# A new order of the middle part of a Mamba and expert layer on eight cores

**Trace summary.** One profiled execution on the slowest core, in us unless ns is written; L12 is line 12 of the kernel. 1 busy time (PEld: TensorE's weight loads), 2 busy tenths in 40 slices (PEclk: granted clock), 3 DMA queues, 4 the chain that ended last, 5 costly groups with the idle time before them and its releaser, 6 DMA issues.

```text
span 308.0 us, 6416 instructions; the slowest of 8 cores (303.5 to 308.0 us)
## 1 busy us (share of the span) xinstructions
PE 281.6 (91%) x2412; PEld 176.7 (57%) x2412; DVE 223.0 (72%) x457; ACT 208.8 (68%) x391; POOL 163.7 (53%) x186
## 2 busy tenths in 40 slices
PE   0678878988979999999999999999999999999995
PEld 0535776453344555454544455787776766466884
DVE  2579639975994867787979855888896387975453
ACT  1438635399999885997998564868996689970000
POOL 1348512039979872895985767567653630640300
PEclk9959657968999999999999999999999999999999
DMA  6999700200301241010280324031110010000001
GB/s 182 300 338 319 250 10 2 71 0 4 106 31 36 68 138 36 3 34 25 30 313 14 71 58 151 3 104 37 36 36 20 21 36 2 0 0 0 2 0 69
DMA packets 11473, 22.79 MB, mean 74 GB/s; under 512 B 1721, under 2 KB 6249, under 8 KB 10930
## 3 DMA queue, kind: packets, MB, share of 16 engines
q1 hardware_dynamic: 11442, 22.38, 23.4%
HBM read 21.30 MB, written 1.07 MB: 73 GB/s over the span
## 4 chain that ended last, share of the span: by engine, by line
PE 71%; DVE 12%; POOL 4%; issue 4%; DMA 4%; ACT 2%; SPq 1%; DVEq 0%; ACTq 0%; POOLq 0%
PE bank L711 12%; PE bank L713 12%; PE bank L712 12%; PE bank L1120 9%; PE bank L979 5%; DMA xbc<-w_x 4%; PE bank L964 3%; PE bank L902 3%; PE bank L916 3%; PE bank L926 3%; PE bank L809 2%; DVE arena L1711 2%; DVE arena L1763 1%; POOL gu_l L1396 1%; PE bank L1103 1%
## 5 line engine op out<-in xcount | busy, mean ns | idle before, releaser
L1120 PE MATMUL bank<-gu_l,xbc 128*128 128x256 f32 x128 | 28.2, 380 | 0.0
L711 PE MATMUL bank<-xh,gu_h 128*128 128x512 f16 (+1 forms) x68 | 25.8, 380 | 1.0 <-DVE arena L1711 0.6
L1120 PEld LDWEIGHTS bank<-gu_l,xbc 128*128 128x128 f32 x128 | 24.2, 190 | 4.1 <-DVE wd_l L1975 0.8
L713 PE MATMUL bank<-xh,gu_l 128*128 128x512 f16 (+1 forms) x68 | 25.8, 379 | 0.0
L712 PE MATMUL bank<-xl,gu_h 128*128 128x512 f16 (+1 forms) x68 | 25.8, 379 | 0.0
L1944 DVE SCALAR_TENSOR_TENSOR xbc<-xbc,parm,bank 128x128 f32<-128x128 f32 x64 | 17.9, 341 | 9.3 <-PE bank L979 9.3
L1975 DVE SCALAR_TENSOR_TENSOR wd_l<-bank,gv,wd_l 128x256 f32<-128x256 f32 x32 | 14.0, 480 | 13.7 <-PE bank L1120 12.9
L1180 ACT ACTIVATE late<-bank,late 128x512 f32<-128x512 f32 x23 | 17.9, 778 | 6.7 <-issue 4.0
L1464 POOL TENSOR_TENSOR arena<-arena 128x512 f32<-128x512 f32 x15 | 19.1, 1273 | 5.5 <-DVE arena L1711 3.8
L1711 DVE SCALAR_TENSOR_TENSOR arena<-bank,late,arena 128x510 f32<-128x510 f32 x29 | 21.4, 739 | 0.0
L1314 ACT ACTIVATE arena<-bank,da 128x128 f32<-128x128 f32 x64 | 17.5, 387 | 5.5 <-PE bank L916 5.4
(11 more groups left out here) (283 smaller groups left out, 822.6 us busy)
## 6 DMA issues: line engine op xcount, KB each, us to landing
xbc<-w_x SPq DMA_DIRECT2D x4, 640.0 KB, 9.5
xbc<-w_down SPq DMA_DIRECT2D x4, 544.0 KB, 8.5
gu_h<-w_z SPq DMA_DIRECT2D x4, 512.0 KB, 5.0
gu_l<-w_out SPq DMA_DIRECT2D x4, 512.0 KB, 5.0
arena<-c_rows SPq DMA_DIRECT2D x32, 64.0 KB, 2.0
arena<-w_rows SPq DMA_DIRECT2D x5, 256.0 KB, 3.9
xbc<-w_gu SPq DMA_DIRECT2D x1, 1152.0 KB, 22.2
arena<-x SPq DMA_DIRECT2D x2, 512.0 KB, 8.4
```

The costliest lines, as they stand in the source:

```text
L711: mm(o, wh, rh, start=start, stop=False)
L713: return mm(o, wl, rh, start=False, stop=stop)
L1120: last = mm(b[:, j * D:(j + 1) * D], xbc[:, n, span(2 * k + j)], wo[:, n, :], start=n == 2 * g, stop=n == 2 * g + 1)
```

**Old kernel.**

| what | value |
|---|---|
| median of 3 runs | 309.89 us (309.15 to 310.39) |
| the profiled execution's own time | 309.83 us |
| its span, slowest core (core 3) | 308.0 us |
| spans of the cores | 303.5 to 308.0 us |
| mean granted clock, core 3, core 0, core 6 | 0.950, 0.959, 0.983 |
| busy: TensorE, VectorE, ScalarE, GpSimd | 281.6, 223.0, 208.8, 163.7 us |

**Computes.**

```python
def _layernorm(x, axis=-1, eps=1e-05): ...

# the mixer, B, L, D = 4, 1024, 256; H, P, G, S = 32, 64, 8, 32 heads, width, groups, state
zxbcdt = (xn @ W_in + b_in) * mup_vector
z, xBC, dt = split(zxbcdt)                       # 2048, 2560, 32 columns
xBC = silu(causal_depthwise_conv(xBC, conv_w, taps=4) + conv_b)
x, Bm, Cm = split(xBC)
dt = softplus(dt + dt_bias)
a = exp(dt * -exp(A_log))
db = dt[..., None, None] * x[..., None] * Bh[:, :, :, None, :]
states = associative_scan(combine, (a, db), axis=1)[1]
y = einsum('blhps,blhs->blhp', states, Ch) + D_param[None, None, :, None] * x
y = y.reshape(Bb, Ll, D_SSM) * silu(z)
y = rmsnorm_by_group(y) * norm_w
mixer = y @ W_out + b_out

# the experts: 8 of width 176, the best 2 of each token, and a shared one of width 704
combine = top2 of softmax(xn @ W_router.T)
shared = (silu_and_mul(xn @ Ws_gate_up) @ Ws_down) * sigmoid(xn @ W_sgate.T)
gu = einsum('th,ehi->eti', xn, We_gate_up)
eo = einsum('eti,eih->eth', silu_and_mul(gu), We_down)
experts = shared + einsum('eth,te->th', eo, combine)

xn = _layernorm(x)
return x + mixer + experts
```

**Modification.** The list MAIN is given in another order. It holds the same 256 entries; no engine gets a step more or less. The order differs nearly all along the list. The start of it, old and new:

```diff
 MAIN = [
-    ("high", (WX, 1)), ("norms", WX), ("high", (WX, 2)), ("own stats", 0), ("feed", 0), ("gram part", 0),
-    ("high", (WX, 3)), ("feed", 1), ("gram part", 1), ("low", (WX, 1)), ("gram part", 2), ("conv", 0), ("tokens", 1),
-    ("gram", WGU), ("silu", 0), ("exp", 0), ("low", (WX, 2)), ("silu", 1), ("own norm", 0), ("conv", 1), ("small", 0),
-    ("low", (WX, 3)), ("add", 0), ("norms", WGU), ("take small", 0), ("add", 1), ("scale", WGU), ("route", 0),
-    ("high", (WGU, 0)), ("small", 1), ("turn", 0), ("spread", WGU), ("route", 1), ("turn", 1), ("largest", WGU),
-    ("gram", WDOWN), ("route", 2), ("comb", 0), ("tokens low", 1), ("experts", 0), ("low", (WGU, 0)), ("experts", 1),
-    ("feed", 2), ("split", (WGU, 1)), ("norms", WDOWN), ("tail", 0), ("split", (WGU, 2)), ("take comb", 0), ("dt", 0),
-    ("dt", 1), ("inner", 0), ("split low", (WGU, 1)), ("hidden high", 0), ("dt", 2), ("feed", 3), ("hidden low", 0),
-    ("spread", WDOWN), ("hidden high", 1), ("inner", 1), ("two banks", 0), ("weigh h", 0), ("weigh h", 1),
-    ("take tail", 0), ("feed", 4), ("conv", 2), ("add", 2), ("largest", WDOWN), ("experts", 2), ("silu", 2),
-    ("tail decay", 0), ("experts", 3), ("conv", 3), ("scale", WDOWN), ("split", (WDOWN, 0)), ("split low", (WGU, 2)),
-    ("feed", 5), ("silu", 3), ("conv", 4), ("inner", 2), ("weigh h", 2), ("experts", 4), ("states", 1), ("add", 3),
-    ("hidden low", 1), ("split low", (WDOWN, 0)), ("hidden low", 2), ("weigh b", 0), ("down", 0), ("inner", 3),
...
+    ("high", (WX, 1)), ("high", (WX, 2)), ("add", 0), ("norms", WX), ("feed", 0), ("gram part", 0), ("feed", 1),
+    ("high", (WX, 3)), ("gram part", 1), ("own stats", 0), ("gram part", 2), ("low", (WX, 1)), ("add", 1),
+    ("tokens", 1), ("exp", 0), ("conv", 0), ("silu", 0), ("own norm", 0), ("conv", 1), ("low", (WX, 2)),
+    ("gram", WGU), ("norms", WGU), ("take small", 0), ("small", 0), ("low", (WX, 3)), ("scale", WGU), ("silu", 1),
+    ("high", (WGU, 0)), ("largest", WGU), ("small", 1), ("spread", WGU), ("turn", 0), ("turn", 1), ("gram", WDOWN),
+    ("route", 0), ("route", 1), ("route", 2), ("comb", 0), ("tokens low", 1), ("experts", 0), ("low", (WGU, 0)),
+    ("experts", 1), ("norms", WDOWN), ("feed", 2), ("split", (WGU, 1)), ("tail", 0), ("dt", 0), ("split", (WGU, 2)),
+    ("take comb", 0), ("split low", (WGU, 1)), ("inner", 0), ("hidden high", 0), ("dt", 1), ("add", 2),
+    ("hidden low", 0), ("feed", 3), ("dt", 2), ("two banks", 0), ("spread", WDOWN), ("inner", 1), ("weigh h", 0),
+    ("hidden high", 1), ("weigh h", 1), ("take tail", 0), ("largest", WDOWN), ("split low", (WGU, 2)),
+    ("tail decay", 0), ("feed", 4), ("experts", 2), ("experts", 3), ("silu", 2), ("split", (WDOWN, 0)), ("add", 3),
+    ("hidden low", 1), ("conv", 2), ("conv", 3), ("experts", 4), ("scale", WDOWN), ("conv", 4),
+    ("split low", (WDOWN, 0)), ("add", 4), ("feed", 5), ("inner", 2), ("hidden high", 2), ("weigh h", 2),
+    ("experts", 5), ("down", 0), ("split", (WDOWN, 1)), ("weigh b", 0), ("hidden low", 2), ("hidden high", 3),
...
```

More of the change, by code:

```diff
@@ L138 @@
-    ("tail decay", 0), ("experts", 3), ("conv", 3), ("scale", WDOWN), ("split", (WDOWN, 0)), ("split low", (WGU, 2)),
-    ("feed", 5), ("silu", 3), ("conv", 4), ("inner", 2), ("weigh h", 2), ("experts", 4), ("states", 1), ("add", 3),
-    ("hidden low", 1), ("split low", (WDOWN, 0)), ("hidden low", 2), ("weigh b", 0), ("down", 0), ("inner", 3),
-    ("weigh h", 3), ("conv", 5), ("hidden high", 2), ("split", (WDOWN, 1)), ("hidden high", 3), ("down", 1),
-    ("split", (WDOWN, 2)), ("turn", 2), ("inner", 4), ("experts", 5), ("hidden high", 4), ("states", 2), ("add", 4),
@@ L143 @@
[L143 to L162, removed]
@@ L163 @@
-    ("hidden high", 14), ("own add", 9), ("own conv", 9), ("take cum", 0), ("down", 11), ("inner", 15),
-    ("own silu", 8), ("weigh h", 15), ("inner", 16), ("own silu", 9), ("down", 12), ("hidden low", 13),
-    ("experts", 15), ("hidden high", 15), ("experts", 16), ("hidden low", 14), ("weigh h", 16), ("hidden low", 15),
+    ("high", (WX, 1)), ("high", (WX, 2)), ("add", 0), ("norms", WX), ("feed", 0), ("gram part", 0), ("feed", 1),
+    ("high", (WX, 3)), ("gram part", 1), ("own stats", 0), ("gram part", 2), ("low", (WX, 1)), ("add", 1),
@@ new lines @@
+    ("split low", (WDOWN, 0)), ("add", 4), ("feed", 5), ("inner", 2), ("hidden high", 2), ("weigh h", 2),
+    ("experts", 5), ("down", 0), ("split", (WDOWN, 1)), ("weigh b", 0), ("hidden low", 2), ("hidden high", 3),
+    ("states", 1), ("turn", 2), ("feed", 6), ("hidden low", 3), ("inner", 3), ("conv", 5), ("silu", 3),
+    ("weigh h", 3), ("down", 1), ("inner", 4), ("hidden high", 4), ("inner", 5), ("weigh h", 4), ("conv", 6),
+    ("experts", 6), ("add", 5), ("hidden low", 4), ("inner", 6), ("states", 2), ("split", (WDOWN, 2)), ("turn", 3),
@@ new lines @@
+    ("silu", 4), ("feed", 7), ("weigh h", 5), ("states", 3), ("down", 2), ("conv", 7), ("high", (WDOWN, 3)),
+    ("experts", 7), ("add", 6), ("high", (WGU, 3)), ("weigh h", 6), ("hidden high", 5), ("turn", 4),
+    ("low", (WDOWN, 3)), ("split low", (WDOWN, 1)), ("silu", 5), ("add", 7), ("down", 3), ("hidden high", 6),
+    ("hidden low", 5), ("inner", 7), ("down", 4), ("states", 4), ("split low", (WDOWN, 2)), ("turn", 5), ("silu", 6),
+    ("down", 5), ("scale out", 0), ("hidden low", 6), ("states", 5), ("turn", 6), ("feed", 8), ("low", (WGU, 3)),
@@ new lines @@
+    ("conv", 8), ("silu", 7), ("down", 6), ("weigh h", 7), ("own", 0), ("silu", 8), ("own conv", 0), ("experts", 8),
+    ("inner", 8), ("weigh h", 8), ("add", 8), ("states", 6), ("turn", 7), ("own", 1), ("edges", 0), ("own conv", 1),
+    ("states", 7), ("hidden high", 7), ("own conv", 2), ("own", 2), ("experts", 9), ("down", 7), ("inner", 9),
+    ("scale out", 1), ("weigh h", 9), ("own silu", 0), ("own silu", 1), ("hidden high", 8), ("own add", 0),
+    ("hidden low", 7), ("turn", 8), ("own conv", 3), ("own", 3), ("inner", 10), ("hidden high", 9), ("experts", 10),
@@ new lines @@
+    ("own", 4), ("weigh h", 10), ("states", 8), ("own conv", 4), ("hidden high", 10), ("own", 5), ("own silu", 2),
+    ("own conv", 5), ("experts", 11), ("own", 6), ("own add", 1), ("own silu", 3), ("down", 8), ("own", 7),
+    ("sums", 0), ("three banks", 0), ("own silu", 4), ("own silu", 5), ("down", 9), ("hidden low", 8), ("inner", 11),
+    ("hidden high", 11), ("own silu", 6), ("state", 0), ("own conv", 6), ("own add", 2), ("experts", 12),
+    ("experts", 13), ("hidden high", 12), ("hidden low", 9), ("own", 8), ("own add", 3), ("experts", 14),
@@ new lines @@
+    ("weigh h", 11), ("own silu", 7), ("own", 9), ("own conv", 7), ("scale out", 2), ("take sums", 0), ("down", 10),
+    ("hidden high", 13), ("inner", 12), ("down", 11), ("weigh h", 12), ("inner", 13), ("weigh h", 13),
+    ("own conv", 8), ("inner", 14), ("weigh h", 14), ("hidden low", 10), ("down", 12), ("own add", 4), ("own add", 5),
+    ("own conv", 9), ("own add", 6), ("own silu", 8), ("take cum", 0), ("inner", 15), ("cum", 0), ("hidden high", 14),
+    ("hidden low", 11), ("own add", 7), ("weigh h", 15), ("own silu", 9), ("inner", 16), ("hidden low", 12),
@@ L166 @@
+    ("own add", 8), ("experts", 15), ("own add", 9), ("hidden high", 15), ("hidden low", 13), ("hidden low", 14),
+    ("experts", 16), ("hidden low", 15), ("weigh h", 16),
 ]
```

**Outcome.** Faster: a run takes 1.4% less time than it did.

The new order took 305.56 us (305.06 to 305.78) against 309.75 us (309.00 to 310.39): a ratio of 0.9864 with a 95% interval from 0.9837 to 0.9890, 4.2 us faster. Ratios here are taken over executions in the fast state alone, since in some executions the cores of one die run at a lower clock, and so they differ a little from the quotient of two medians.

What follows compares the result with a forecast made beforehand. TensorE was taken to bound the kernel from about 80 us, leaving gains only before. Terms of -1.5, -3.5, +1.5, 0 and +1.0 summed to -2.5 us, giving 307.4 us, range 304.3 to 311.2.

Steps and rivals of the forecast that it cites:

- The transposes start 1.5 us earlier: Before the token transposes: a low part of w_x no longer stands between conv 0 and the normalisation; -1.5 us.
- The small products at full clock, 3.5 us less: 32 small fp32 products: shorter waits ahead keep the clock up, 6.99 us becomes some 3.5; -3.5 us.
- 1.5 us lost by the third low part of w_x behind the small results: VectorE, ahead of scale and routing: this low part leaves idle time for the first expert block's path; +1.5 us.
- The spread before the turns, and both SiLUs behind the exponential's table load, at no cost: Spread precedes turns, which wait for both SiLUs: a hole of some 4 us at an already low clock; 0.
- 1.0 us lost by the tail's table load ahead of feed 4: ScalarE near 78 us: tail's exponential with 1.28 us load precedes feed 4, TensorE waits up to 1.5 us longer; +1.0.
- The rest of the order can hardly gain: From about 80 us: TensorE, busy 184.38 of 185 us between 95 and 280, leaves a new order hardly any gain.
- the full-clock cores as the floor: Cores that already hold the full clock gain little and set the floor for the time; no size given.

Runs made afterwards that it cites:

- the kernel with only the rest of the order new: Kernel before with the new order only from "take tail" on, the start in the old order: 309.40 us against 310.42, ratio 0.9977.
- the new start with the old rest: Kernel before with the new order only up to "take tail" (about 66 us), the rest in the old order: 308.55 us against 310.42.
- the two entries alone: Kernel before with two VectorE entries moved: second low part of w_x behind conv 1, third behind "take small"; 308.96 us against 310.42, ratio 0.9973.

**Why the prediction was right, and where its terms were off.**

The main cause of the measured 4.2 us is the granted clock of TensorE in one short stretch, on the cores that end last; it is worth about 3 us of them. In the old order TensorE waited 1.79 us for the normalised tokens, then 0.73 us between the two groups of transposes. Behind the second group stands a short Gram matrix (18 bf16 matmuls), and then the 32 small fp32 products. On two of the eight cores of the profiled execution the granted clock was 0.50, the 1.2 GHz level, from the Gram matrix on: it took 2.00 us and the small products 6.99. On two others (cores 5 and 7) the clock fell at about the same place but came back within the small products: 2.13 us, then 3.97 and 4.28 us. On the last four it stayed up there: 1.2 us, then 3.71 to 3.93. The result of the small products opens the path to the expert blocks, so the two slowest cores stayed behind to the end, and the slowest core is what is timed. In the new order the first wait is 0.42 us, the Gram matrix takes 1.2 us and the products 3.71 to 3.83 us on all cores, and the cores end within 1.1 us of each other. The Gram matrix and the small products on core 3, then on core 5, of the kernel before:

```profile
33.43 2.00 PE L763 MATMUL bank<-xbc 128*128 128x128 bf16 x18
35.23 6.99 PE L749 MATMUL bank<-wsm,arena 128*128 128x41 f32 x32
```

```profile
34.48 2.13 PE L763 MATMUL bank<-xbc 128*128 128x128 bf16 x18
36.41 3.97 PE L749 MATMUL bank<-wsm,arena 128*128 128x41 f32 x32
```

It was shown from both sides. The old order with idle matmuls in the waits, every step in its place, took 307.47 us against 310.42, 0.9915 of the kernel before (0.9889 to 0.9941). The new order with the second low part of w_x put back ahead of the normalisation was at 1.0009 (0.9974 to 1.0044).

The second reading is of the step that releases the first expert block. It waits for the first low part of w_gu, which VectorE makes (L1603 before, L1604 after). The kernel before on core 3, then the kernel after on core 0:

```profile
50.79 2.35 DVE L1603 SCALAR_TENSOR_TENSOR gu_l<-xbc,up_s,gu_h 128x2048 f16<-128x2048 f32 x1
53.39 0.38 PE L711 MATMUL bank<-xh,gu_h 128*128 128x512 f16 x1 [0.42 <-DVE gu_l L1603]
```

```profile
47.40 2.35 DVE L1604 SCALAR_TENSOR_TENSOR gu_l<-xbc,up_s,gu_h 128x2048 f16<-128x2048 f32 x1
50.00 0.38 PE L712 MATMUL bank<-xh,gu_h 128*128 128x512 f16 x1 [0.17 <-issue]
```

In both the first expert matmul starts 0.25 us after the low part ends; in the kernel after this holds on all eight cores. From the end of the small products to that matmul it took 11.1 to 11.4 us before and 12.6 us after.

Point by point:

- **The transposes start 1.5 us earlier: right.** Measured 1.4 us, on the slowest cores against the Gram matmuls that precede them. But the old order with filled waits, with nothing earlier, reached the tail's matmuls at 58.6 to 60.5 us, against 58.8 to 59.7 us of the new order: what the earlier start won, the moved low part of w_x took back (next but one).
- **The small products at full clock, 3.5 us less: right in kind, a little too small.** 6.99 us became 3.76, 3.2 us less, and the Gram matrix ahead of them, which the forecast left out, went from 2.00 to 1.19. From the start of the transposes to the end of the small products it took 10.67 us before and 6.66 us after, 4.0 us less.
- **1.5 us lost by the third low part of w_x behind the small results: right.** From the end of the small products to the first expert block it took 1.4 us more (11.2 and 12.6 us on the slowest cores). Two kernels bear it out. With only the two low parts moved, ScalarE and TensorE in their old order, it took 12.6 to 13.3 us. With this low part alone put back into the new order it took 11.3 to 12.4 us.
- **The spread before the turns, and both SiLUs behind the exponential's table load, at no cost: right as long as the low part stands where it does.** TensorE waits 4.16 us for the SiLUs, then does 2.82 and 1.06 us of turns and 3.66 us of Gram matrix, and reaches the comb step at 49.22 us, 1.7 us later behind the small products than before. Yet this chain alone would have let the first expert block begin 0.2 to 1.1 us earlier than it did (the start of the comb step and 0.44 us, its length where nothing else is waited for), so it cost nothing. It sets the time once the low part is out of the way: that is why putting it back won less than 1.4 us. The Trainium skill, "ScalarE: Activation LUTs", section "What ACT_TABLE_LOAD costs", gives about 1283 ns for the load and another 1380 ns to drain; the trace agrees with the first (1.28 us) and shows no second, since the SiLUs start 1.30 us after the load began.
- **1.0 us lost by the tail's table load ahead of feed 4: wrong, the step that failed.** TensorE's wait there was 0.58 us before (at 78.47 us) and 0.59 us after (at 75.09 us). The load was where it was feared, but the scale of w_down kept VectorE until 73.5 us, and ScalarE had given the block for the next convolution at 73.4 us all the same.
- **The rest of the order can hardly gain: wrong too.** From the tail to the scan the cores took 129.0 to 129.2 us before (one 130.7) and 127.7 us after, 1.4 us less, where the forecast had nothing; the kernel with only the rest of the order new had 127.6 to 127.8 us. TensorE's idle time between 80 and 180 us was 1.78 us (15 - 13.39 and 85 - 84.83) and is 0.79 us (15 - 14.21). A wait of 1.1 us for the weighted B and one of 0.5 us ahead of a turn are gone, and one of 0.8 us is new. The rest of the 1.4 us is not idle time: TensorE was also busy 0.4 us less (125.95 and 125.54 us). Of it 0.6 us was lost again from the scan to the end.

Put together, slowest core against slowest core: -1.4 for the transposes, -4.0 for the clock, +1.4 for the low part, and +0.6 because this core already stood 0.6 us later ahead of the transposes (28.68 and 29.25 us), are -3.4 at the first expert block (53.39 and 50.00 us) and -3.3 at the tail. Then come 0 for the tail's table load, -1.4 up to the scan and +0.6 behind it, with rounding -4.2. The forecast had -3.5, +1.0 and 0. The start's sum came so near by luck in part: the 0.5 us that the clock gave beyond its term stands against the 0.6 us of this core's later begin. The 1.7 us by which the whole forecast fell short are the loss that did not come and the later gain, less what the scan took back.

The forecast named the full-clock cores as the floor: they "gain little". They gained 1 us, which fits the 1.4 us of the later order less what the scan took back.

The Trainium skill, "TensorE: Matmul & The Clock Gate", Part 1, says that the clock has two states, 1.2 and 2.4 GHz, and that the same kernel shows different counts of slow matmuls from run to run, since the monitor's phase is free. The traces agree: the products take 6.99 or about 3.7 us, with others at 3.9 to 4.3 where the clock changes inside them, and which cores take 6.99 differs between the profiled executions of two kernels with the same start (cores 0 and 3 before; cores 0 and 4 with the old start and the new rest). The slowest of the eight cores is then one that fell.

What stays open: the new start with the old rest gained less than the traces show at the tail (308.55 against 310.42 us, ratio 0.9976, 0.9940 to 1.0012). The stretch of the scan up to the first gate product took 38.4 to 40.2 us on it and 37.8 us before, and TensorE waited there up to 1.45 us for the low part of w_z. The 512 KB piece of w_z took 6.0 to 7.9 us to land on its eight cores, 5.0 to 6.8 us before. In the new order as a whole it took 4.8 to 7.6 us, and only 0.2 to 0.5 us was lost. Whether the cores, now closer together in time, get in each other's way at the memory was not tried.

**What to carry to other kernels.**

Where eight cores run the same program and the slowest is timed, look at one stretch on all cores before costing it. A group of matmuls with two durations on different cores (6.99 and 3.71 us here) was a fall of the clock, and it was worth about 3 of its 4 us though the mean over the cores is small. Look then at the waits ahead of the group, not in it: shortening one by 1.4 us by the order of another engine gave back 4.0 us of matmul time, and 32 idle matmuls put into the waits of the old order kept the clock up as well and made the kernel 0.85% faster.

Judge a moved step at the point that waits for it. Counted from the small products, the comb step began no earlier with the third low part of w_x out of the way, and the first expert block did. Where two paths to such a point are nearly of one length, as here, undoing the loss on one wins only up to the other.

**What was not expected of the hardware.**

- After waits of 1.79 and 0.73 us the granted clock was at 0.50 on some cores, and TensorE was busy for all of the 8.00 us from 36 to 44 us at that level. In the profiled executions of the three kernels with these waits (before, new rest alone, normalisation put back) the small products took 6.99 us on seven of 24 cores; on eleven more the Gram matrix just ahead took 2.05 to 2.13 us instead of 1.2, and the products 3.9 to 4.3. So the clock fell on 18 of 24 cores. In those of the four kernels whose first wait was about 0.4 us or less (new order, new start alone, the two entries alone, third low part put back) it fell there on one of 32. On that one core TensorE also waited 0.43 us for w_gu, but another waited 0.39 us for it and its clock stayed up.
- All eight cores ran dense matmuls together from 95 to 280 us with a granted clock of 1.00 in the profiled executions. The same page of the Trainium skill, in its note on the peak-current limiter, expects 1.95 GHz once three cores of a die do so; the rows here do not show it, and the measurement decides.
- The same transfers in the scan take quite different times on the eight cores of one execution: 5.0 to 6.8 us for 512 KB of w_z before, 4.8 to 7.6 us after. For the tokens that are read again the times rose, from 3.4 to 5.5 us before to 5.0 to 6.1 us after; why was not tried.
